# Softmax attention: three score banks and four peak banks in PSUM, in place of four and three

## The reference, cut to the part that the change touches

The whole program is a chain of position-wise layers, a squared-score attention, a mixture of experts over tokens, and last a softmax attention with a routed layer behind it. Only the last stage is touched: for each image 1024 tokens of 32 channels, 4 heads of 8.

## Time and profile before

| | before |
|---|---|
| time, median of 3 runs | 975.31 us (973.62 to 976.86) |
| profiled execution, its own time | 978.25 us |
| its span on the slowest core | 976.7 us |
| PE busy | 769.4 us (79%) |
| DVE busy | 707.6 us (72%) |
| ACT busy | 624.3 us (64%) |
| L2297 DVE, 512 maxima over 128x512 | 323.0 us, 682 ns of one |
| L1989 ACT, exponentials of 128x512 | 277.1 us, 612 ns of one |
| L2125 PE, peak tiles | 177.4 us, 408 ns of one |
| L2098 PE, score tiles | 164.2 us, 386 ns of one |
| L2113 PE, weights times values | 137.9 us |

### The profile page before, as it was taken

The page is one execution under the profiler, slowest core; times in us unless marked ns, Lnnn a source line. Parts: engine busy times, 40 slices in busy tenths (PEclk is TensorE's granted clock), DMA queues, the critical chain, the costliest instruction groups (busy, mean ns, idle before and its releaser), DMA issues.

```text
span 976.7 us, 20765 instructions; the slowest of 8 cores (965.9 to 976.7 us)
## 1 busy us (share of the span) xinstructions
PE 769.4 (79%) x6076; PEld 328.9 (34%) x6076; DVE 707.6 (72%) x1321; ACT 624.3 (64%) x974; POOL 412.1 (42%) x543
## 2 busy tenths in 40 slices
PE   1339278799888888746689999999998999988973
PEld 1333053254344344335225333333333333322221
DVE  6445455888888875763786888989898999888123
ACT  1233118788888788920203687888888887977861
POOL 7420426677677656612420212343535344313231
PEclk9999568899999999975565899999999999999995
DMA  8600220000000000000000000000000000000000
GB/s 240 200 3 14 46 56 7 6 2 6 7 2 1 2 1 2 1 1 1 1 0 1 2 1 1 1 8 1 7 2 6 2 6 2 2 6 1 7 6 5
DMA packets 28326, 16.36 MB, mean 17 GB/s; under 512 B 22508, under 2 KB 25341, under 8 KB 28221
## 3 DMA queue, kind: packets, MB, share of 16 engines
q1 hardware_dynamic: 27627, 14.99, 6.1%
q10 hardware_dynamic: 594, 0.05, 0.0%
HBM read 12.94 MB, written 2.10 MB: 15 GB/s over the span
## 4 chain that ended last, share of the span: by engine, by line
PE 34%; DVE 8%; issue 5%; ACT 3%; POOL 1%; DVEq 0%; POOLq 0%; ACTq 0%
PE d_p_o L2113 10%; PE d_p_s L2098 7%; PE d_p_k L2125 7%; DVE d_peaks L2297 6%; ACT d_wt L1989 2%; PE d_p_s L2214 2%; PE d_p_s L2172 1%; PE d_p_s L2086 1%; PE d_p_s L2162 1%; PE d_p_s L2153 1%; POOL d_rstd L1916 1%; PE d_p_k L820 1%; PE d_p_k L2147 1%; PE d_p_s L2182 1%; ACT d_answers L1985 0%
## 5 line engine op out<-in xcount | busy, mean ns | idle before, releaser
L2297 DVE TENSOR_REDUCE d_peaks<-d_p_k 128x1 f32<-128x512 f32 x512 | 323.0, 682 | 37.3 <-PE d_p_k L2125 34.7
L1989 ACT ACTIVATE d_wt<-d_p_s 128x512 f32<-128x512 f32 x512 | 277.1, 612 | 57.8 <-PE d_p_s L2098 56.7
L2125 PE MATMUL d_p_k<-d_kT,d_qT 64*128 64x512 bf16 x512 | 177.4, 408 | 28.3 <-DVE d_peaks L2297 23.6
L2098 PE MATMUL d_p_s<-d_qT,d_kT 64*128 64x512 bf16 x512 | 164.2, 386 | 1.1
L1108 ACT ACTIVATE b_wt<-b_sq 128x2048 f32<-128x2048 f32 (+3 forms) x96 | 140.0, 1481 | 8.7 <-PE b_p_o L1190 8.5
L2113 PE MATMUL d_p_o<-d_wt,d_v_pad 128*32 128x512 f32 x1024 | 137.9, 611 | 3.9 <-ACT d_o_sb L1994 3.3
L1016 POOL TENSOR_TENSOR b_sq<-b_sq 128x1024 f32<-128x1024 f32 (+1 forms) x64 | 109.9, 1738 | 53.0 <-DVE b_sq L1355 52.9
L1092 ACT ACTIVATE b_sq<-b_p_s 128x1024 f32<-128x1024 f32 (+2 forms) x128 | 95.5, 758 | 43.6 <-PE b_p_s L1177 41.4
L1190 PE MATMUL b_p_o<-b_wt,b_v_pad 128*32 128x512 f32 (+3 forms) x768 | 88.2, 534 | 0.4 <-ACT b_wt L1108 0.4
L1355 DVE TENSOR_TENSOR b_sq<-b_p_s,bc_tri 128x1024 f32<-128x1024 f32 (+1 forms) x64 | 68.4, 1086 | 26.2 <-PE b_p_s L1177 25.6
L2098 PEld LDWEIGHTS d_p_s<-d_qT,d_kT 64*128 64x128 bf16 x512 | 39.7, 93 | 136.8 <-issue 125.7
(11 more groups left out here) (308 smaller groups left out, 1199.1 us busy)
## 6 DMA issues: line engine op xcount, KB each, us to landing
a_w<-in_L_conv_W SPq DMA_DIRECT2D x16, 512.0 KB, 13.4
a_xt<-in_x SPq DMA_DIRECT2D x4, 256.0 KB, 5.1
t<-a_rows SPq DMA_DIRECT2D x4, 256.0 KB, 2.9
b_x_in<-t SPq DMA_DIRECT2D x8, 128.0 KB, 2.4
out<-d_result SPq DMA_DIRECT2D x8, 128.0 KB, 2.3
bc_hankel<-in_pos_ext SPq DMA_DIRECT2D x1, 512.0 KB, 12.3
bias_whole<-in_b_late SPq DMA_DIRECT2D x1, 456.0 KB, 3.6
bias_whole<-in_b_silu SPq DMA_DIRECT2D x1, 288.0 KB, 11.2
```

Source lines behind the costliest of these rows:

```text
L1989: act.activation(wt[:, n % RING, :], tile(n)[:, :], ACT.Exp, scale=SCALE).then_inc(s_used, 1)
L2098: pe.matmul(seat(n)[:, :], kT[rows, win.slot("own"), h // 2, kb * P:(kb + 1) * P], qT[rows, win.slot("own"), h // 2, qc * HALF:(qc + 1) * ...
L2125: pe.matmul(free_bank((m, r))[:, :], qT[rows, slot, g, j * P:(j + 1) * P], kT[rows, slot, g, half * HALF:(half + 1) * HALF], start=True, s ...
L2297: dve.tensor_reduce(peaks[:, m, r:r + 1], bank((m, r))[:, :], X, ALU.max).then_inc(k_used, 1)
```

```diff
 ER = 8
 QKV = 3 * C
 FIRST, LAST = -2, B
-S_BANKS, K_BANKS = 4, 3
+S_BANKS, K_BANKS = 3, 4
 EXPS = 2 * J * H
 GROUPS = EXPS // H
 PAIRS = J * 2 * 2
```

## The result

| | before | after |
|---|---|---|
| time, median | 975.92 us (973.62 to 976.86) | 989.38 us (987.76 to 990.78) |
| ratio, 95% interval | | 1.0141 (1.0117 to 1.0165) |
| span of the profiled core | 976.7 us | 987.8 us |

The kernel is 13.5 us slower (975.92 to 989.38), where the forecast was 981. These are the lines of the page after, the busy times and the groups that the table of before also shows (line, engine, shapes, count | busy us, mean ns | idle us before them and what ended it).

What follows compares the result with a forecast made beforehand. No engine has much slack (TensorE, VectorE, ScalarE busy 46.2, 44.9, 41.9 of 50 us), so the banks between them let each run ahead. Sum: 975.3 + 10 + 5 - 9 = 981 us, range 967 to 994.

Steps and rivals of the forecast that it cites:

- the direction: Whole kernel: forecast slower, 981 us from 975.3; chances slower 0.56, faster 0.28, same 0.16.
- TensorE's order makes a late bank stop everything behind it: Softmax stage: TensorE issues scores, peaks and weight-times-value matmuls in one order, so a bank late for either consumer blocks the rest.
- The fourth score of a group that waits for the second exponential: Thirteen groups per image with a transposed middle tile: score starts 0.2 to 0.3 us later; 21 us gross, half hidden, +10.
- The expert pairs: Two groups per image, with two copies between the scores: +0.3 us in each of 16 groups, +5 us.
- The peak bank: Fourth peak bank absorbs VectorE's side work: half of the 18.3 us that TensorE's peaks wait for VectorE returns, -9 us.

## Why the prediction was wrong: the direction held, the loss was more than twice the forecast

**Main cause.** The forecast was 981 us, a loss of 6 us. The kernel became 13.5 us slower (975.9 to 989.4 us) because the fourth score bank is worth about 32 us in the softmax stage (from the first score for the exponentials to the end) and the fourth peak bank (for the tiles whose row maxima VectorE takes) only about 16 us there. Both numbers come from a kernel with three score banks and three peak banks: its stage took 476.0 us, that of the kernel before 443.7, that of the changed kernel 460.0. A further 2.8 us came back ahead of the stage, where peaks run and no scores: from the first peak to the first score 55.5 us became 52.7, in the mean of the cores. So 32.3 - 16.0 - 2.8 = 13.5 us, and 13.5 was measured. The largest part of the 32 us is in two of the 16 groups of each image (a group is four score tiles and what goes with them), groups 9 and 10, which hold the pairs of expert products. With four score banks kept and only the seats around these pairs waiting as if there were three, the stage was 20.1 us longer; with only all other seats waiting so, 13.7 us. What the peak bank returns comes where there are peaks: the last image's scores run without them, and that window alone is 8.5 us longer of the stage's 16.3.

**That TensorE's order makes a late bank stop everything behind it: right.** The engines did the same work after the change (TensorE busy 770.1 us for 769.4), and lost time to waiting. Once peak matmuls stand behind a blocked score, VectorE starves, although its own ring has a bank more: its wait for peaks rose from 32.6 to 43.3 us.

**The fourth score of a group that waits for the second exponential, forecast at 0.2 us in thirteen groups of each image, half of it hidden, +10 us: right in mechanism, near in size, in part by luck.** With three banks' waits for all scores except around the expert pairs, the stage was 13.7 us longer. The 0.2 us was well read: groups 14 and 15, from which it was taken, went from 2.81 to 2.99 us and from 2.84 to 3.04. Other groups grew too (group 3 from 2.95 to 3.28 us, group 6 from 2.79 to 3.01, group 8 from 2.89 to 3.07), and groups 1, 2, 4, 5 and 7 stayed within 0.02 us; that VectorE holds those anyway is argued, not measured. The count was wrong: of the thirteen groups two are those of the expert pairs, which the sum priced a second time, and one has two small tiles, so ten have one, while group 0, which has none, grew from 3.12 to 3.28 us. What the sum left out is the last window, which has scores and no peaks: it took 4.9 us of the 13.7, so that 8.8 us belong to the windows that the forecast described.

**The expert pairs, forecast at +5 us: the step that failed.** I took a single delay of 0.3 us for each of 16 groups. Measured were 20.1 us, that is 1.44 us for each of the 14 groups in which scores stand beside a pair. The prediction counted the delay of one wait, but a pair takes two seats at once, and the waits form a chain through both engines. With three banks the pair's joint wait needs the exponential of the group's own first score (0.83 us of idle TensorE; before, the second pair of an image waited 0.54 us and the first did not wait). Both biases and both products follow. Only then can ScalarE copy the first tile, after 1.61 us of idleness, and the group's last score needs the bank that this copy frees (0.41 us of idle TensorE, where it had started before the copy). The weight-times-value matmuls, 1.06 us, stand behind it. The group of the second pair went from 4.16 to 5.22 us. Over both groups of an image, 2.74 us longer together, the later start of the pair makes 1.2 us and the last score's wait for the copy 1.5. When the changed kernel took the banks of a pair one after the other (bias, product, bias, product), groups 9 and 10 took 9.43 us of an image for 10.48, and the stage 454.3 us for 460.0. Both waits are gone from its rows, so the chain is what had cost the time; the 1.69 us of the 2.74 us that remain per image are what this order costs itself, as its two products run nearly one after the other.

**The peak bank, forecast at -9 us: right in mechanism, half in size.** I took half of TensorE's recorded wait for VectorE (18.3 us). Measured were 16.0 us in the stage and 2.8 ahead of it, although that recorded wait itself fell only by 9.2 us, to 9.1. A blocked peak also delays the score behind it, and so ScalarE, which no row of that wait shows. ScalarE's own rows fit this: with three score banks in both, its wait for scores was 71.1 us with three peak banks and 57.0 with four, on the same core. How the 18.8 us divide between these ways was not measured. Most of the return is in four groups in which VectorE has 0.8 to 2.0 us of other work beside the maxima: with three score banks in both, group 0 went from 3.28 to 2.52 us, group 5 from 3.33 to 2.97, group 11 from 3.40 to 3.11 and group 12 from 3.86 to 3.15. Such work alone does not decide it: group 6 has 0.75 us of it and stayed at 3.0.

**Sum.** The two large misses were opposite: 15 us too little at the expert pairs and 10 us too little for the peak bank, with 4 us more at the other scores, and the two halves of the score bank's price overlap by 1.5 us. So 6 + 15 + 4 - 10 - 1.5 = 13.5 us of loss. The sign was luck in part: with the peak bank priced at its 18.8 us and the other two terms as forecast, the sum would have been 971.5 us, a faster kernel.

The Trainium skill says in "Perfetto Trace Analysis", section "Matmul Optimizations", to ensure that all 8 PSUM banks are used. The runs agree: with seven in use (three for scores, three for peaks, one for the outputs) the stage took 476.0 us, with eight 460.0 or 443.7. They also show that for the same eight banks the division between two rings is worth 16 us of this stage.

## What to carry to other kernels

When buffers move from one ring to another, list for each seat which read it will wait for at the new distance, and look first at steps that take two seats at once or that put two copies between tiles: there a shorter ring turns overlap into a serial chain of both engines. Price that chain from start to start of its group, not as one delay. A recorded wait is a poor price for a bank where one engine issues for two consumers, since each blocked issue can delay the other consumer as well: here the row fell by 9.2 us and the kernel gained 18.8. A kernel with the bank taken away and nothing given in return separates the two sides in one run. Stretches in which one consumer is absent should be priced by themselves: here the last window, with scores and no peaks, took 4.9 us of 13.7.

## What the runs showed that I had not expected

The parts of the cost were additive to a degree that I had not expected in a pipeline of three nearly full engines: groups 9 and 10 took 10.48 us of an image in each of the three kernels that had the near waits and the joint wait at the pairs, whatever the other waits and the peak ring were, and 7.74 us in the two that hadn't. Only in the last window did the two halves of the score bank's price overlap, by 1.5 us. Restricting only the 10 seats around the pairs made the kernel slower (996.9 us in its lowest run) than the full change (987.8 us in its lowest), which restricts every score seat but has the fourth peak bank.
